# A language-model tower on one core: token mixing ahead of the token values at a sequence's end, three maxima moved into the next sequence's first steps, value and attention blocks in other banks

## The chip, the cores and the metric

The kernel runs on one core of one Trainium2 chip. Five engines work side by side: TensorE (PE) multiplies, with its weight loads in a row of their own (PEld), VectorE (DVE), ScalarE (ACT), GpSimd (POOL) and SyncE (SP), which issues the DMAs. They meet through semaphores. The metric is the time of one execution on the device in microseconds; less is better.

## The reference, cut to what matters

Four sequences (B = 4) of 512 tokens, width 256, 16 heads of 16. Each sequence goes through a token-mixing layer, attention with a layer norm ahead of it, and a feed-forward part.

```python
e = one_hot(idx, 256)
K = (pos_embd @ e) @ Wk.T;  Q = e @ Wq.T            # pos_embd: lower triangular Toeplitz of v
h = tril(Q @ K.T) @ (e @ Wv.T) + 0.001               # token mixing
q, k, v = layernorm(h) @ qkv_w.T + qkv_b             # 16 heads
h = h + softmax(q @ k.T / 4) @ v @ out_w.T + out_b
h = h + ffn(layernorm(h))                            # 256 -> 1024 -> 256, exact gelu, low-rank terms
```

## The kernel before

Everything is kept on the core and done sequence by sequence; each engine has its own instruction stream, written out by hand, and a prologue in front of a loop over the sequences (b = 0 to 2, then the last one). Fp32 products are done in split form: each factor has a high part (`_h`) and a low part (`_l`, what the high part leaves), and three products make one. So nearly each result in PSUM is read twice: ScalarE copies the high part, then VectorE subtracts it from the bank for the low part. PSUM has eight banks of 128 x 512, and all of the order is a matter of which bank is free.

Attention of one sequence has 16 steps (`STEPS`), four for each of four groups of heads (`NG`); a step s has four blocks i. For each there are:

- a *score* (line 1038, `scores_for_max`): q by k into a bank given by `max_bank`, of which VectorE takes the row maxima (line 689, `max_of`; semaphore `reduced`). There are 64 of them in a sequence, numbered 0 to 63. `turn_max` (line 1045) transposes the 16 maxima of a group, ScalarE and VectorE split them (`max_high`, `max_low`), and SyncE stacks them as two more rows of q (`stack_max`, semaphore `max_in`).
- an *attention block* (line 1106, `scoresT_block`): k by q with the maxima subtracted, into a bank given by `scoresT_bank`, of which ScalarE makes the exponential (line 502, `exped`). It needs the exponential three blocks before it; with four banks (from block `WIDE` on) the one four before it.
- at the end of a step the *weighing* of the values by the exponentials of the step before (line 1119, `weigh_values`), into bank 6.

The scores run ahead of the attention blocks. The first 24 (`LEAD`) of a sequence are issued before its first step: 20 (`FFN_MAX`) beside the feed-forward part of the sequence before, four at that sequence's end. The other 40 stand in the loop, one with each attention block (`more_scores`), in the first step two each with blocks 2 and 3.

At the end of a sequence's loop body TensorE also does the token layer's first products for the sequence after the next one: the query products (`qg_product`, line 936; ScalarE copies them out at line 423), the token *values* (`ev_product`, line 954; copies at line 428, semaphore `ev_made`) and the *mixing* by the Toeplitz matrix (`mix_product`, line 944; ScalarE at 432, VectorE's low part at 613, semaphores `mix_h` and `mix_l`). The mixing reads a one-hot matrix that GpSimd builds (line 398, semaphore `hot_made`). Mixing products use banks 2 and 3, the values banks 0 to 3, and the first attention blocks banks 0 to 2, so the third attention block and the first score (bank 3) of the new sequence wait for `mix_l`. Line 1344 (`z_turned`) and line 1361 (`LOW_SUM`) are the last pieces of the feed-forward part.

In steps 10 to 13 (`ATT_STEP`) the token layer's attention products of the next sequence (`att_product`, line 918) stand between the attention blocks, in banks 3 and 4 in turn (`ATT`), so the third waits for the low part (`att_l`, line 625) of the first and the fourth for that of the second. The last sequence has none. In step 6 the scores of the fourth group of heads begin (number 48); their stacks are loaded by six DMAs that SyncE issues once attention block 15 is done (`k_rows`, `q_rows`).

`keep_busy` are fillers: matmuls without use between the prologue's scores.

## Time and profile before

| | us |
|---|---|
| timed runs, median | 516.54 |
| timed runs, all three | 518.81, 516.54, 513.04 |
| the profiled execution, its own time | 518.24 |
| the profiled execution, span from first to last instruction | 516.5 |
| around the span (518.24 - 516.5) | 1.7 |

The profile is one execution. Its times count from the span's start. A matmul's recorded duration is longer than the distance to the next one, since they are pipelined: distances between starts tell what one costs. "Idle before" in brackets is the engine's idle time ahead of a row and the instruction that ended it. The granted clock (PEclk) is 1.00 at 2.4 GHz and 0.50 at 1.2 GHz. The profile has three seams between sequences; each begins for our purpose at the transposes of line 1344.

### The profile page before, as it was taken

To read this page: it belongs to the slowest core of one execution; us is meant where nothing else is said; L and a number is where in the kernel's file an instruction comes from. 1 tells how busy PE (TensorE), PEld (TensorE's weight loads), DVE (VectorE), ACT (ScalarE), POOL (GpSimd) and SP (SyncE) were. 2 spreads that over 40 slices of the span, in tenths; PEclk is the share of its full clock that TensorE was granted. 3 is DMA by queue.
4 is the path that set the end of the run, shared out by engine and by line. 5 is a ranking of instruction groups with operands and counts; after the bars stand their busy time and mean duration, and the time that the engine had idled before them with its cause. 6 is when DMAs were issued, how large, how long until landed. Compare 5 with 4: busy or idle time off the path is not lost.

```text
span 516.5 us, 8240 instructions
## 1 busy us (share of the span) xinstructions
PE 482.6 (93%) x2676; PEld 333.0 (64%) x2676; DVE 329.5 (64%) x698; ACT 280.3 (54%) x501; POOL 63.6 (12%) x88
## 2 busy tenths in 40 slices
PE   4998899999999999999999999999999999997895
PEld 2976465566778855566778864566778864535694
DVE  3673867744867958735767968835767967814524
ACT  6765046665453456666443466666443466683450
POOL 4127000001200320001110320001110320001200
PEclk9999859999999979999999999999999999999998
DMA  7436024000340234000260044000350144000001
GB/s 224 174 48 76 22 41 63 1 3 22 69 55 2 40 63 62 1 1 3 66 73 0 23 79 62 1 1 13 65 64 0 30 75 63 3 1 2 0 1 41
DMA packets 14837, 21.12 MB, mean 41 GB/s; under 512 B 3169, under 2 KB 7137, under 8 KB 14817
## 3 DMA queue, kind: packets, MB, share of 16 engines
q1 hardware_dynamic: 14816, 20.87, 22.4%
q8 instruction: 11, 0.18, 0.2%
q14 instruction: 10, 0.07, 0.1%
HBM read 5.92 MB, written 2.10 MB: 16 GB/s over the span
## 4 chain that ended last, share of the span: by engine, by line
PE 76%; DVE 7%; DMA 5%; ACT 5%; issue 3%; SPq 3%; POOL 1%; DVEq 1%; ACTq 0%; POOLq 0%
PE bank L1106 11%; PE bank L1038 11%; PE bank L1119 10%; PE bank L1272 9%; PE bank L1281 9%; PE bank L918 6%; DMA q_stack<-qk_l 4%; PE bank L1019 4%; PE bank L944 3%; DVE row_max L689 3%; PE bank L936 2%; PE bank L954 2%; PE bank L1194 2%; PE bank L1002 1%; SPq L269 1%
## 5 line engine op out<-in xcount | busy, mean ns | idle before, releaser
L689 DVE TENSOR_REDUCE row_max<-bank 128x1 f32<-128x512 f32 x256 | 165.0, 685 | 46.7 <-PE bank L1038 45.4
L502 ACT ACTIVATE probs<-bank 128x512 f32<-128x512 f32 x256 | 138.7, 601 | 77.5 <-PE bank L1106 76.9
L1038 PE MATMUL bank<-k_stack,q_stack 80*128 80x512 f32 x256 | 109.7, 432 | 5.9 <-DVE tokT_l L613 2.1
L1106 PE MATMUL bank<-q_stack,k_stack 98*128 98x512 f32 x256 | 102.1, 438 | 0.1
L1106 PEld LDWEIGHTS bank<-q_stack,k_stack 98*128 98x128 f32 x256 | 47.2, 196 | 59.4 <-ACT probs L502 39.0
L1119 PE MATMUL bank<-probs,v_ext 128*32 128x512 f32 x512 | 69.8, 618 | 0.7 <-ACT probs L502 0.7
L1038 PEld LDWEIGHTS bank<-k_stack,q_stack 80*128 80x128 f32 x256 | 50.4, 198 | 29.4 <-DVE row_max L689 14.6
L1281 PE MATMUL bank<-w_h,hot 128*128 128x272 f32 x256 | 56.9, 289 | 0.0
L360 POOL TENSOR_TENSOR rstd<-var_eps,minus_half 128x2 f32<-128x2 f32 x16 | 11.7, 729 | 273.7 <-DVE var_eps L640 273.7
L1281 PEld LDWEIGHTS bank<-w_h,hot 128*128 128x128 f32 x256 | 43.6, 189 | 0.5
L1281 PE MATMUL bank<-w_l,hot 128*128 128x272 f32 x128 | 36.9, 288 | 0.0
L547 ACT ACTIVATE probs<-bank,b_col 128x512 f32<-128x512 f32 x32 | 21.8, 682 | 23.9 <-PE bank L1276 23.9
L541 ACT ACTIVATE hot<-probs 128x512 fp32r<-128x512 f32 x32 | 20.2, 633 | 21.0 <-PE bank L1281 20.5
L858 DVE TENSOR_TENSOR hot<-probs,hot 128x512 fp32r<-128x512 f32 x32 | 21.9, 685 | 15.0 <-PE bank L1281 11.5
L445 ACT ACTIVATE qk_h<-bank,qk_bias 128x512 fp32r<-128x512 f32 x16 | 10.9, 689 | 27.7 <-PE bank L1019 27.7
L1281 PEld LDWEIGHTS bank<-w_l,hot 128*128 128x128 f32 x128 | 24.2, 189 | 2.3
L394 POOL TENSOR_TENSOR h<-h,b_row 128x256 f32<-128x256 f32 x16 | 11.4, 740 | 107.5 <-PE bank L1281 88.5
L1272 PE MATMUL bank<-xT_h,w_h 128*128 128x512 f32 x64 | 21.6, 413 | 2.6 <-ACT xT_h L440 1.4
L1119 PEld LDWEIGHTS bank<-probs,v_ext 128*32 128x32 f32 x512 | 10.2, 109 | 19.6 <-issue 8.8
L1272 PE MATMUL bank<-xT_h,w_l 128*128 128x512 f32 x64 | 22.0, 395 | 0.0
L667 DVE TENSOR_TENSOR xT_l<-bank,xT_h 128x512 fp32r<-128x512 f32 x16 | 10.6, 686 | 17.4 <-ACT xT_h L440 17.4
L1272 PE MATMUL bank<-xT_l,w_h 128*128 128x512 f32 x64 | 19.7, 399 | 0.0
(177 smaller groups left out, 768.0 us busy)
## 6 DMA issues: line engine op xcount, KB each, us to landing
k_stack<-qk_h SPq DMA_DIRECT2D x32, 128.0 KB, 3.9
q_stack<-qk_h SPq DMA_DIRECT2D x32, 128.0 KB, 5.0
k_stack<-qk_l SPq DMA_DIRECT2D x16, 128.0 KB, 4.4
q_stack<-qk_l SPq DMA_DIRECT2D x16, 128.0 KB, 5.3
out_dram<-h SPq DMA_DIRECT2D x16, 128.0 KB, 3.8
probs<-in_idx_dram SPq DMA_DIRECT2D x5, 256.0 KB, 3.3
probs<-in_wqkvT_dram SPq DMA_DIRECT2D x1, 768.0 KB, 6.6
probs<-in_w2T_dram SPq DMA_DIRECT2D x1, 768.0 KB, 8.8
```

What stands on the lines that cost most here:

```text
L502: act.activation(probs_ring[:, s % PROBS, i, :], bank[scoresT_bank(n)], ACT.Exp, scale=float(HD) ** -0.5).then_inc(S["exped"], 1)
L541: act.activation(hidT[0][:, k % RING_H, :], gelu[:, k % GELUS, :], ACT.Copy).then_inc(S["hid_h"], 1)
L547: act.activation(gelu[:, k % GELUS, :], bank[UP[k % 3]], ACT.Gelu, bias=b1_col[:, k:k + 1])\
L689: dve.reduce_max(row_max[:, g % 2, at:at + 1], bank[max_bank(n, first)], axis=AX.X)\
L858: dve.tensor_tensor(hidT[1][:, k % RING_L, :], gelu[:, k % GELUS, :], f32(hidT[0][:, k % RING_H, :]), ALU.subtract).then_inc(S["hid_l"], 1)
L918: last = pe.matmul(out, lhs(a, k), rhs(c, k), start=(n == 0), stop=(n == len(passes) - 1))
L1019: last = pe.matmul(bank[QK[n]], wqkvT[a][:, k, P * f:P * (f + 1)], tokT[c][:, k, :], start=(k == 0 and a == 0 and c == 0), stop=(k == ND - ...
L1038: pe.matmul(bank[max_bank(n, first)], q_stack[0:80, g % SLOTS, at + P * i:at + P * (i + 1)], k_stack[0:80, g % SLOTS, at:at + T], start=Tr ...
L1106: pe.matmul(bank[scoresT_bank(n)], k_stack[0:STK, g % SLOTS, T * i + P * kb:T * i + P * (kb + 1)], q_stack[0:STK, g % SLOTS, T * i:T * (i ...
L1119: last = pe.matmul(bank[6][VW * i:VW * (i + 1), :], v_ext[:, kb, GH * g + i, :], probs_ring[:, s % PROBS, i, :], start=(kb == 0), stop=(kb ...
L1272: pe.matmul(bank[UP[k % 3]], w1[a][:, j, P * k:P * (k + 1)], xT[c][:, j, :], start=(n == 0), stop=False)
L1281: last = pe.matmul(bank[SUM[i]][:, 0:WX], hidT[a][:, k % (RING_H, RING_L)[a], P * i:P * (i + 1)], w2[c][:, k, :], start=(k == 0 and n == 0 ...
```

## The change

1. At the end of a sequence's loop body TensorE does the two mixing products ahead of the four value products, the second query product split around the first mixing product; ScalarE copies in that order. The values go to banks 0, 1, 6 and 7 (`EV`), the last after the output's sums have been read (`out_made`). The prologue keeps banks 0 to 3 (`EV_ZERO`).
2. `LEAD` goes from 24 to 21: three scores, with their maxima, leave the end (in the prologue with their fillers) and stand in the loop. The first steps have now 5 scores each (steps 0 to 2, the fifth with block 3), and all later score banks are 3, 4 and 5 in turn. In step 6 (`STACK`) the first block has no score and the last has two.
3. The first attention block waits for the first value copy, the second for the second; the first score waits for `mix_l` and `qk_l`. The weighing of step 0 no longer waits for maxima.
4. The attention products go to banks 3, 4, 5, 3 and their sums to 4, 3. The fourth waits for the low part of the first alone. Four banks for attention blocks begin at block 48 instead of 44 (`NARROW`), in another turn.
5. VectorE makes the one-hot of the sequence after next ahead of `max_low`, and `low2` ahead of `qk_low` 2.

What stands in a row on TensorE between the value or mixing products and the new sequence's first scores, before (L944 mixing, `tokT_l` behind `mix_l`; L1106 attention blocks, L1038 scores):

```order
L944 MATMUL bank3<-toep_l,hot 128x256
L944 MATMUL bank3<-toep_l,hot 128x128
L1378 REGISTER_ALU
L1378 COMPARE_AND_BRANCH
L1106 MATMUL bank0<-q_stack,k_stack 128x512 [waits max_in0]
L1106 MATMUL bank1<-q_stack,k_stack 128x512
L1106 MATMUL bank2<-q_stack,k_stack 128x512 [waits mix_l]
L1038 MATMUL bank3<-k_stack,q_stack 128x512 [waits reduced,mix_l]
L1038 MATMUL bank4<-k_stack,q_stack 128x512 [waits reduced]
L1106 MATMUL bank0<-q_stack,k_stack 128x512 [waits exped]
```

and in the changed kernel (L952 values, L1104 attention blocks, L1036 scores):

```order
L952 MATMUL bank7<-wvT_h,hot 128x256 [waits out_made]
L952 MATMUL bank7<-wvT_h,hot 128x256
L952 MATMUL bank7<-wvT_l,hot 128x256 x2
L1375 REGISTER_ALU
L1375 COMPARE_AND_BRANCH
L1104 MATMUL bank0<-q_stack,k_stack 128x512 [waits max_in0,ev_made]
L1036 MATMUL bank3<-k_stack,q_stack 128x512 [waits reduced,qk_l,mix_l]
L1104 MATMUL bank1<-q_stack,k_stack 128x512 [waits ev_made]
L1036 MATMUL bank4<-k_stack,q_stack 128x512 [waits reduced]
L1104 MATMUL bank2<-q_stack,k_stack 128x512
```

The values stand last now, and the first score has moved from behind the third attention block to behind the first.

On TensorE at the end of step 1 and in step 2, where the second group's maxima are transposed, before (L1119 weighing, L1045 transpose):

```order
L1119 MATMUL bank6<-probs,v_ext 32x512 [waits exped,reduced]
L1119 MATMUL bank6<-probs,v_ext 32x512 x3
L1106 MATMUL bank2<-q_stack,k_stack 128x512 [waits exped]
L1038 MATMUL bank5<-k_stack,q_stack 128x512 [waits stack_in2,reduced]
L1106 MATMUL bank0<-q_stack,k_stack 128x512 [waits exped]
L1038 MATMUL bank3<-k_stack,q_stack 128x512 [waits reduced]
L1045 MATMUL bank7<-one_r,row_max 16x128 [waits reduced]
```

and in the changed kernel (L1115 weighing, L1043 transpose):

```order
L1115 MATMUL bank6<-probs,v_ext 32x512 [waits exped]
L1115 MATMUL bank6<-probs,v_ext 32x512 x3
L1104 MATMUL bank2<-q_stack,k_stack 128x512 [waits exped]
L1036 MATMUL bank4<-k_stack,q_stack 128x512 [waits reduced]
L1104 MATMUL bank0<-q_stack,k_stack 128x512 [waits exped]
L1036 MATMUL bank5<-k_stack,q_stack 128x512 [waits stack_in2,reduced]
L1043 MATMUL bank7<-one_r,row_max 16x128 [waits reduced]
```

Before, the two scores of this piece are numbers 32 and 33, now 31 and 32; the transpose needs the maxima of 0 to 31 in both.

The diff:

```diff
@@ -29,11 +29,12 @@
 SLOTS = 3
 MG = GH * NT
 FFN_MAX = MG + 4
-LEAD = MG + 8
+LEAD = FFN_MAX + 1
 ONE_BANK = 12
 STEPS = NG * NT
 ATT_STEP = 10
-NARROW = 11
+STACK = 6
+NARROW = 12
 WIDE = GH * NARROW
 LAST = STEPS - 2
 GELUS = 4
@@ -164,9 +165,10 @@
         bank = [pb(f"bank{n}", [P, T])[:, :] for n in range(8)]
 
 
-        QG, EV, MIX = (0, 1, 0, 1), (0, 1, 2, 3), (2, 3)
+        QG, EV, MIX = (0, 1, 0, 1), (0, 1, 6, 7), (2, 3)
         ATT_FIRST, TOK_FIRST, EV_FIRST, MIX_FIRST = (4, 5, 6, 7), (0, 1), (0, 1, 0, 1), (0, 1)
-        ATT, TOK = (3, 4, 3, 4), (3, 4)
+        EV_ZERO = (0, 1, 2, 3)
+        ATT, TOK = (3, 4, 5, 3), (4, 3)
         TOK_TURN, ATT_TURN, FFN_TURN = (3, 4), (7, 6), (0, 1)
         QK, V, PROJ = (3, 4, 2, 3), (7, 6), (0, 1, 2, 5)
         ODD, EVEN, LOW1, LOW2 = 5, 5, 7, 4
@@ -179,11 +181,11 @@
                 return 4 + n % 3
             if n < FFN_MAX:
                 return 5 if n < ONE_BANK else 4 + n % 2
-            return 5 + n % 2 if n < LEAD else 3 + n % 3
+            return 5 if n < LEAD else 3 + n % 3
 
         def scoresT_bank(n):
 
-            return n % 3 if n < WIDE else (2, 0, 1, 5)[(n - WIDE) % 4]
+            return n % 3 if n < WIDE else (0, 1, 2, 5)[(n - WIDE) % 4]
 
         idx_in = sem("idx_in")
         cols_in = sem("cols_in")
@@ -459,7 +461,7 @@
             tok_queries(first)
             for j in range(ND):
                 mix_high(first, j)
-            tok_values(first)
+            tok_values(first, EV_ZERO)
             def att_high(wait, k, banks):
                 wait("att_masked", k + 1)
                 act.activation(att[0][:, tri[k]:tri[k] + T - P * k], bank[banks[k]][:, P * k:T], ACT.Copy)\
@@ -557,9 +559,9 @@
                 if more:
                     qk_high(wait_next, 3)
                     tok_queries(seq_waits(act, b, 2))
-                    tok_values(seq_waits(act, b, 2))
                     for j in range(ND):
                         mix_high(seq_waits(act, b, 2), j)
+                    tok_values(seq_waits(act, b, 2))
 
             with act.Fori(0, B - 1) as b:
                 sequence(b, True)
@@ -878,28 +880,24 @@
                     dve.tensor_tensor(h[:, i, :], bank[SUM[i]][:, 0:D], h[:, i, :], ALU.add)\
                         .then_inc(S["sum_added"], 1)
                 if more:
-                    max_low(wait_next, 0)
                     dve.wait_ge(idx_in, b * 16 + 48)
                     for j in range(ND):
                         one_hotT(j)
-                    qk_low(wait_next, 2)
+                    max_low(wait_next, 0)
                 wait("low2_h", 1)
                 dve.tensor_tensor(low2[32:64, :], bank[LOW2][32:64, :], f32(low2[32:64, :]), ALU.subtract)\
                     .then_inc(S["low2_l"], 1)
                 if more:
+                    qk_low(wait_next, 2)
                     max_of(wait_next, FFN_MAX)
                     qk_low(wait_next, 3)
-                    max_of(wait_next, FFN_MAX + 1)
                 for half in range(2):
-                    if more and half:
-                        max_of(wait_next, FFN_MAX + 2)
                     wait("sum_added", 2 * half + 2)
                     wait("low_sum", half + 1)
                     two = h[:, 2 * half:2 * half + 2, :]
                     dve.tensor_tensor(two, bank[LOW_SUM[half]].rearrange("p (n d) -> p n d", n=2), two, ALU.add)\
                         .then_inc(S["out_made"], 1)
                 if more:
-                    max_of(wait_next, LEAD - 1)
                     for j in range(ND):
                         mix_low(seq_waits(dve, b, 2), j)
 
@@ -958,8 +956,8 @@
 
             def att_product(wait, k, banks):
                 wait("mix_l", ND)
-                if banks is ATT and k >= 2:
-                    wait("att_l", k - 1)
+                if banks is ATT and k == NT - 1:
+                    wait("att_l", 1)
                 split_product(bank[banks[k]][:, P * k:T], lambda a, j: mixT[a][:, j, P * k:P * (k + 1)],
                               lambda c, j: qgT[c][:, j, P * k:T], ND).then_inc(S["att_sum"], 1)
 
@@ -987,7 +985,7 @@
             for i in range(NT):
                 if i >= ND:
                     first("mix_l", i - 1)
-                ev_product(first, i)
+                ev_product(first, i, EV_ZERO)
             for k in range(NT):
                 att_product(first, k, ATT_FIRST)
             first("ev_made", NT)
@@ -1110,8 +1108,6 @@
                 def weigh_values(s):
 
                     g, kb = s // NT, s % NT
-                    if s == 0:
-                        wait("reduced", LEAD)
                     wait("exped", GH * (s + 1))
                     if kb == 0 and g >= 1:
                         wait("attT_made", g)
@@ -1154,7 +1150,6 @@
                         if (s, i) == (ATT_STEP + 1, 3):
                             att_product(wait_next, 3, ATT)
                         if (s, i) == (ATT_STEP + 2, 3):
-                            wait_next("att_l", 3)
                             for n in (0, 1):
                                 tok_product(wait_next, n, TOK)
                         if (s, i) == (ATT_STEP + 3, 1):
@@ -1172,13 +1167,18 @@
                 for s in range(STEPS):
                     g, kb = s // NT, s % NT
                     for i in range(GH):
-                        if (s, i) == (0, 2):
-                            wait_next("mix_l", 1)
+                        if s == 0 and i < 2:
+
+
+                            wait_next("ev_made", i + 1)
+                        if more and (s, i) == (ATT_STEP + 2, 3):
+                            wait_next("att_l", 3)
                         scoresT_block(s, i)
-                        if (s, i) == (0, 2):
+                        if (s, i) == (0, 0):
                             wait_next("mix_l", ND)
-                        if s or i >= 2:
-                            more_scores(1 if s else 2)
+                            wait("qk_l", 4)
+                        if s < LAST:
+                            more_scores(2 if i == 3 and s in (0, 1, 2, STACK) else 0 if (s, i) == (STACK, 0) else 1)
                         if s >= LAST and i == 2:
                             weigh_values(s - 1)
                         between(s, i)
@@ -1348,14 +1348,10 @@
 
                     wait_later = seq_waits(pe, b, 2)
                     qk_product(3)
-                    wait_next("max_l", 1)
-                    scores_for_max(b, 1, FFN_MAX)
                     wait_later("hotT_made", ND)
                     wait("sum_added", 2)
                     tok_queries(wait_later, 0)
                 wait("sum_added", NT)
-                if more:
-                    scores_for_max(b, 1, FFN_MAX + 1)
                 wait("low2_l", 1)
                 for i in range(NT):
                     last = pe.matmul(bank[LOW_SUM[i // 2]][:, D * (i % 2):D * (i % 2 + 1)],
@@ -1363,17 +1359,18 @@
                     if i % 2:
                         last.then_inc(S["low_sum"], 1)
                 if more:
-                    tok_queries(wait_later, 1)
-                    scores_for_max(b, 1, FFN_MAX + 2)
+                    wait_next("max_l", 1)
+                    scores_for_max(b, 1, FFN_MAX)
+                    qg_product(wait_later, 1, 0)
+                    wait_next("qk_l", 3)
+                    mix_product(wait_later, 0)
+                    qg_product(wait_later, 1, 1)
+                    wait_next("qk_l", 4)
+                    mix_product(wait_later, 1)
                     for i in range(NT):
-                        if i >= ND:
-                            wait_next("qk_l", i + 1)
+                        if i == NT - 1:
+                            wait("out_made", 2)
                         ev_product(wait_later, i)
-                        if i == 1:
-                            scores_for_max(b, 1, LEAD - 1)
-                    for j in range(ND):
-                        wait_later("ev_made", ND + j + 1)
-                        mix_product(wait_later, j)
 
             with pe.Fori(0, B - 1) as b:
                 sequence(b, True)
```

## Rows read from the trace of the kernel before

**Rows 1.** The page: busy us and count of TensorE; its granted clock in 40 slices.
```profile
PE 482.6 (93%) x2676; PEld 333.0 (64%) x2676; DVE 329.5 (64%) x698; ACT 280.3 (54%) x501; POOL 63.6 (12%) x88
...
PEclk9999859999999979999999999999999999999998
```

**Rows 2.** The waits: engine, line, waited for; us in total, times, longest.
```profile
PEld bank L1038 <- DVE row_max L689: 14.6, 41, 1.1
...
PE bank L1038 <- DVE tokT_l L613: 2.1, 3, 0.7
...
PE bank L1038 <- DMA q_stack<-qk_l: 1.7, 4, 0.5
```

**Rows 3.** TensorE's timeline, second seam: start us, us, engine, line, what [idle before].
```profile
299.71 0.85 PE L944 MATMUL bank<-toep_h,hot 128*128 128x512 f32 x4 [0.22 <-ACT ev_pool L428]
...
302.30 0.91 PE L1106 MATMUL bank<-q_stack,k_stack 98*128 98x512 f32 x3
303.95 0.73 PE L1038 MATMUL bank<-k_stack,q_stack 80*128 80x512 f32 x2 [0.74 <-DVE tokT_l L613]
304.52 0.39 PE L1106 MATMUL bank<-q_stack,k_stack 98*128 98x512 f32 x1
304.75 0.98 PE L1038 MATMUL bank<-k_stack,q_stack 80*128 80x512 f32 x2
...
308.05 1.06 PE L1119 MATMUL bank<-probs,v_ext 128*32 128x512 f32 x8
```

**Rows 4.** VectorE's, ScalarE's and GpSimd's timelines at the same seam.
```profile
303.13 0.69 DVE L613 TENSOR_TENSOR tokT_l<-bank,tokT_h 128x512 fp32r<-128x512 f32 x1 [0.58 <-ACT tokT_h L432]
304.48 4.88 DVE L689 TENSOR_REDUCE row_max<-bank 128x1 f32<-128x512 f32 x8 [0.67 <-PE bank L1038]
...
297.86 2.28 ACT L428 ACTIVATE ev_pool<-bank 128x512 fp32r<-128x512 f32 x4 [0.34 <-PE bank L954]
...
291.17 4.20 POOL L398 TENSOR_SCALAR hot<-iota_free,idx_now 128x256 fp32r<-128x256 f32 x4
```

**Rows 5.** TensorE's timeline: first and second seam's ends; step 6 of the second.
```profile
173.55 0.60 PE L1344 MATMUL bank<-one_r,attT 128*80 128x128 f32 x4
...
206.46 0.49 PE L1106 MATMUL bank<-q_stack,k_stack 98*128 98x512 f32 x1
...
291.65 0.60 PE L1344 MATMUL bank<-one_r,attT 128*80 128x128 f32 x4
...
321.88 0.49 PE L1106 MATMUL bank<-q_stack,k_stack 98*128 98x512 f32 x1
322.83 0.47 PE L1038 MATMUL bank<-k_stack,q_stack 80*128 80x512 f32 x1 [0.45 <-DMA q_stack<-qk_l]
```

**Rows 6.** Windows: busy us (count) of each engine, then PEclk, DMA share, GB/s.
```profile
173.50:206.40 32.90, 31.86 (x153) 19.42 (x151) 23.95 (x41) 21.21 (x40) 6.59 (x8) 0.90 0.40 65
291.60:321.80 30.20, 29.15 (x153) 17.92 (x151) 23.59 (x41) 20.86 (x40) 6.59 (x8) 1.00 0.44 71
...
62.00:75.00 13.00, 12.64 (x34) 7.80 (x33) 10.14 (x16) 4.57 (x8) 0.00 (x0) 0.50 0.32 61
```

**Rows 7.** TensorE's timeline, the transpose of maxima in step 2, second seam.
```profile
310.10 0.28 PE L1045 MATMUL bank<-one_r,row_max 128*16 128x128 f32 x1
```

**Rows 8.** TensorE's timeline in front of the loop and in its first steps.
```profile
63.12 0.80 PE L1038 MATMUL bank<-k_stack,q_stack 80*128 80x512 f32 x1 [0.36 <-DVE row_max L689]
...
73.87 1.77 PE L1119 MATMUL bank<-probs,v_ext 128*32 128x512 f32 x8
```

**Rows 9.** TensorE's timeline around the fourth attention product, second sequence.
```profile
226.00 0.64 PE L1106 MATMUL bank<-q_stack,k_stack 98*128 98x512 f32 x2
226.94 0.33 PE L918 MATMUL bank<-xT_h,tokT_h 128*128 128x128 f32 x1 [0.30 <-DVE hot L625]
```

**Rows 10.** ScalarE's and TensorE's timelines in step 11 of the last sequence.
```profile
453.92 4.20 ACT L502 ACTIVATE probs<-bank 128x512 f32<-128x512 f32 x8 [0.43 <-PE bank L1106]
...
454.51 1.06 PE L1119 MATMUL bank<-probs,v_ext 128*32 128x512 f32 x8
```

## The prediction

> **What bounds the kernel now.** I read the page first. TensorE is busy for 93% of the span, and the row of the granted clock has two places below full speed, near 60 us and near 190 us [rows 1]. So the end is set by TensorE's work, its idle gaps and its clock. The change takes no matmul of the loop away (in front of the loop it drops three fillers), so it can only win gaps, clock, or the time of a wait. The table of waits names three that it touches [rows 2]: score blocks (L1038) that wait for a bank which VectorE's row maxima (L689) have not read yet (14.6 us in 41 waits, all in the weight-load column, so only partly lost), score blocks that wait for the low part of the token mixing (tokT_l, 2.1 us in 3), and one that waits for a stack's DMA (1.7 us in 4).
>
> I then read TensorE in order of time at the seam between two sequences; rows 3 are the second of three seams. Three losses are visible. The mixing products start at 299.71 after 0.22 us of idle for a copy of the token values. They end at 302.30, and the new sequence issues three attention blocks (L1106) within 0.7 us, but the fourth row starts only at 303.95: it waits for VectorE's tokT_l, whose last row ends at 303.13 + 0.69 = 303.82 [rows 4]. From there VectorE sets the pace: eight maxima in 4.88 us, 0.60 apart and 0.68 long, while TensorE could issue a score and an attention block in 2 x 0.235 = 0.47. The first weighing of values (L1119) starts at 308.05, 5.75 us after the first attention block. With nothing to wait for, the blocks follow at 0.235, as from 304.52 to 304.75.
>
> **The clock.** The first seam has the same instructions but is longer: from the transposes of L1344 to the 25th attention block it is 206.46 - 173.55 = 32.91 us, the second 321.88 - 291.65 = 30.23 [rows 5]. The granted clock of those stretches is 0.90 and 1.00 [rows 6]. So one stretch at the lower level (1.2 GHz) cost 2.7 us. TensorE had been through the gaps just described before it fell. In front of the loop the clock is at 0.50 from 62 to 75 us as well [rows 6].
>
> **The change part by part.** The sum is made against the profiled execution's 518.24 us; the three timed runs are 513.04 to 518.81 with a median of 516.54, so the profile lies 1.7 above the median.
>
> *Up to the first attention block.* Three of four scores leave the sequence's end (3 x 0.235 = 0.70), and the 0.22 of waiting for the values goes, because the mixing now follows two query products, whose copies on ScalarE are older. Against that stands one more restart of about 0.1 after a wait (the two scores from 303.95 take 0.57 to the next block, not 0.47). The block starts 0.85 earlier. What could take it back is the one-hot matrix that the mixing reads: GpSimd builds it from 291.17 to 295.37 [rows 4]; the first mixing product would now start about 4.5 us after 291.65, at 296.1, so 0.7 of slack is left. The value products' four copies (2.28 us [rows 4]) now stand ahead of the first exponential. They begin about when the second of four value products starts, and end some 0.9 us after the first attention block. The fourth attention block, which needs the first exponential, is then about 0.1 late, beside the pace of VectorE.
>
> *The first two steps.* The wait for tokT_l (0.95 from slot to start [rows 3]) is gone: it is ready about 0.5 us before the first score now. But ten maxima, not eight, are issued in these steps, and with three banks a score waits for the maximum three before it. The tenth score therefore starts after the seventh maximum: first score 0.235 after the first attention block, 0.43 until its maximum starts, 6 x 0.60, 0.68 and 0.07, then 0.34 to the weighing: 5.35 us in place of 5.75, a gain of 0.40. One score less has been issued by then, which is given back in the third step: 0.24.
>
> *A new wait in the third step.* The transpose of the maxima (L1045) needs 32 of them. Now it stands behind score 32 with score 31 just two blocks ahead; before, score 31 was a weighing ahead and the transpose started at once, at 310.10 [rows 7]. Score 31's maximum ends 0.43 + 0.68 = 1.11 us after the score's start, and the transpose's slot comes 3 x 0.235 = 0.70 after it: with 0.1 of signalling it waits 0.5. Behind it in TensorE's queue is everything; nobody else hides it. Bounds: 0 if VectorE's start is the same as in a filled step, 0.7 if its queue of three maxima is longer. I take 0.5.
>
> A seam gives 0.85 + 0.40 - 0.24 - 0.50 = 0.51, three of them 1.5 us. From both sides: nothing at all, or 1.0 each without the new wait.
>
> *Into the first sequence.* From score 20 at 63.12 to the weighing at 73.87 TensorE has 12 scores, 4 fillers and 8 attention blocks in 10.75 us at 0.43 each, at half clock [rows 8]. Now it has 11, 1 and 8: 8.6 us, the weighing at about 71.8. When the clock comes back at 74.6, TensorE is about 1.4 us of full-clock work further; less 0.24 for the score still to come and part of the new wait I take 0.8 (0 to 1.8).
>
> *Step seven.* The score that waits for the third stack's DMA starts at 322.83, 0.95 after the attention block ahead of it [rows 5], where 0.34 is the rule. The change puts a second attention block ahead of it: 0.24 of the wait is filled, four times: 1.0 (0 to 1.0).
>
> *Attention products.* The fourth starts at 226.94, while the two blocks ahead of it began at 226.00 and take 0.47 [rows 9]: it waits for the low part of the second, whose bank it shared, idle 0.30 and later by about 0.45 in all. In the new banks it waits for the first alone, which comes a whole product earlier. Three times 0.45 is 1.35 (0 to 1.35).
>
> *Step twelve.* One step more runs on three banks instead of four. In the first three sequences attention products lie between. In the last ScalarE has no gap there (eight exponentials in 4.20 us [rows 10]): the fourth block must wait for the end of the step's first exponential, at 454.5, where the weighing started at 454.51, and ScalarE then runs dry for about 0.4. Cost 0.4 (0 to 0.6).
>
> Sum: -1.5 - 0.8 - 1.0 - 1.35 + 0.4 = -4.25 us, which is 514.0 with the clock as profiled. The gaps of the first seam shrink from about 1.5 us to pieces of 0.1 to 0.5, so I expect it to keep its clock: 2.7 less, 511.3 us. That is 7.0 under the profile, 5.2 or 1.0% under the median.
>
> **A rule that speaks against it.** The traces show one low stretch in three like seams, so small gaps can go with it. The Trainium skill, in "TensorE: Matmul & The Clock Gate", section "A second HAM failure mode: psum-queue depth-cycling", says that short idles between groups of matmuls that cycle through PSUM banks can make the clock swing between its levels. The new order keeps that cycling, on three banks and now for ten maxima. By that rule the 2.7 us would come at more seams instead of going. The one seam in three agrees as far as it goes; no run yet says which part of the seam does it.
>
> **The rivals.**
> - *One seam still falls.* For it: same instructions, one in three before; against: the 0.95 gap is gone. Time 514.0.
> - *The lead is eaten by VectorE.* The first two steps and the transpose together wait for maxima as long as TensorE came earlier: no gain at seams and in front of the loop, 511.3 + 1.5 + 0.8 = 513.6. For it: ten maxima at 0.60 are 6.0 us, against 4.2 of TensorE's 18 blocks; against: the sum above has that pace in it.
> - *The first stretch of low clock goes too.* It lasted 13 us at half speed, so at most 6.5 us, 504.8, more likely 507 to 509. Against: it holds by 62 us, and the first instruction that is changed comes behind score 20 at 63.12 [rows 8]. For: the fastest run was 5.2 below the profile.
> - *Slower: the clock falls at every seam.* The place is the bank-paced first two steps and the new wait behind them. Priced at 2.7 for each: 514.0 + 2 x 2.7 = 519.4; with stretches as long as that in front of the loop, up to 6.5 each, 530.8. It decides from the third low stretch on: one gives 514.0, two 516.7 (the median of before), three 519.4.
>
> **How the numbers follow.** Forecast 511.3 (own range 509.3 to 512.8): 44%. One seam falls: 22%. Lead eaten: 12%. First stretch gone: 12%. Slower: 10%, half of it by over 1%. A measurement here tells about 1% from no change; 1% under the median is 511.4, in the middle of the forecast's own range. So faster by over 1%: a bit over half of 44 plus 12 plus some of the clock's luck, 48%; within 1%: 45%; slower by over 1%: 7%. The range is 507.0 to 517.5: it takes in the unknown terms at their good ends and the cases with one or two low stretches, and leaves out the rest.
>
> **What would show it.** At each seam: mixing products without idle ahead of them, the first attention block 0.85 us earlier from L1344, 5.35 us from it to the weighing, a wait of about 0.5 ahead of the maxima's transpose in the third step, 0.7 instead of 0.95 ahead of the third stack's score, no idle ahead of the fourth attention product, and 29.7 us from L1344 to the 25th block at clock 1.00. Wrong would be: a granted clock under 1.00 at a seam, a mixing product waiting for GpSimd's one-hot, or a transpose that waits a microsecond.

## The result and the profile after

The changed kernel takes 510.78 us (median of 6 runs, 509.76 to 511.48) against 516.48 for the kernel before it (6 runs beside them, 513.04 to 518.81). The ratio is 0.989, 95% interval 0.986 to 0.993. Its profiled execution took 511.24 us with a span of 509.5, where that of before took 518.24 with 516.5: 7.0 us less.

The page, busy time of the engines and granted clock, to be read beside [rows 1]:

```profile
PE 479.4 (94%) x2673; PEld 333.5 (65%) x2673; DVE 331.7 (65%) x698; ACT 280.4 (55%) x501; POOL 62.7 (12%) x88
...
PEclk9999959999999999999999999999999999999898
```

The digit below 9 near 190 us is gone, the one near 65 us has stayed, and a new 8 stands near 475 us. The waits of the changed kernel (engine, line, waited for; us in total, times, longest), beside [rows 2]:

```profile
PEld bank L1036 <- DVE row_max L691: 15.6, 47, 1.1
...
PEld bank L1043 <- DVE row_max L691: 4.5, 5, 1.5
...
PE bank L1036 <- DMA q_stack<-qk_l: 0.8, 4, 0.2
```

No score waits for tokT_l any more, the four waits for the stack's DMA have shrunk from 1.7 to 0.8 us, and the transpose of the maxima (L1043) waits for VectorE: the new wait. The second seam on TensorE, beside [rows 3, 5, 7]:

```profile
286.51 0.60 PE L1344 MATMUL bank<-one_r,attT 128*80 128x128 f32 x4
...
289.75 0.39 PE L1036 MATMUL bank<-k_stack,q_stack 80*128 80x512 f32 x1
289.98 0.63 PE L934 MATMUL bank<-hot,g_mat_h 128*128 128x512 f32 x2
...
295.35 0.39 PE L1104 MATMUL bank<-q_stack,k_stack 98*128 98x512 f32 x1
...
300.77 1.07 PE L1115 MATMUL bank<-probs,v_ext 128*32 128x512 f32 x8
...
302.58 0.40 PE L1036 MATMUL bank<-k_stack,q_stack 80*128 80x512 f32 x1
303.29 0.28 PE L1043 MATMUL bank<-one_r,row_max 128*16 128x128 f32 x1 [0.30 <-DVE row_max L691]
...
315.38 0.73 PE L1104 MATMUL bank<-q_stack,k_stack 98*128 98x512 f32 x2
316.32 0.47 PE L1036 MATMUL bank<-k_stack,q_stack 80*128 80x512 f32 x1 [0.20 <-DMA q_stack<-qk_l]
```

The stages are the differences of such starts. The windows (us, TensorE's busy time and count, granted clock, DMA share, GB/s), beside [rows 6]:

```profile
62.00:75.00 13.00, 12.63 (x33) 0.51 0.33 62
173.30:202.10 28.80, 28.38 (x153) 1.00 0.46 74
286.50:315.40 28.90, 28.49 (x154) 1.00 0.46 74
```

| Stage | before, us | after, us | change | predicted |
|---|---|---|---|---|
| start of the program to the transpose of maxima ahead of the loop | 58.77 | 59.78 | +1.01 | 0 |
| from there to the 25th attention block of the first sequence | 29.61 | 29.26 | -0.35 | -0.8 |
| second and third seam, L1344 to the 25th block | 30.23, 30.19 | 28.87, 28.86 | -1.36, -1.33 | -0.51 each |
| first seam | 32.91 | 28.82 | -4.09 | -0.51 and -2.7 of clock |
| 25th to 41st block, four times | 13.46 to 13.52 | 13.23 to 13.27 | -0.23 to -0.26 | -0.24 each |
| 41st block to the weighing behind the fourth attention product, three times | 7.79, 7.80 | 7.17 to 7.23 | -0.63, -0.57, -0.56 | -0.45 each |
| last sequence, 45th block to the weighing behind it | 1.12 | 1.61 | +0.49 | +0.4 |
| last sequence, from the last weighing to the last L1344 | 42.90 | 44.37 | +1.47 | 0 |

The rows add up to -6.9 of the 7.0. The first row lies ahead of everything that was changed; such starts differ by 2 us between executions of the kernels here (58.4 to 60.7).

### The profile page after: what moved, and what is told of

It reads as the page before. It is cut to its first block, busy times and chain, and to the rows that moved or that the text cites. A ratio compares the mean times of both kernels' runs of the same rounds, so it can differ in the third digit from the quotient of the medians.

```text
span 509.5 us, 8218 instructions
## 1 busy us (share of the span) xinstructions
PE 479.4 (94%) x2673; PEld 333.5 (65%) x2673; DVE 331.7 (65%) x698; ACT 280.4 (55%) x501; POOL 62.7 (12%) x88
## 4 chain that ended last, share of the span: by engine, by line
PE 75%; DVE 8%; DMA 5%; ACT 4%; issue 3%; SPq 3%; POOL 1%; DVEq 1%; POOLq 0%
PE bank L1104 11%; PE bank L1115 10%; PE bank L1272 10%; PE bank L1036 9%; PE bank L1281 9%; PE bank L916 6%; DVE row_max L691 4%; DMA q_stack<-qk_l 4%; PE bank L1017 4%; PE bank L942 2%; PE bank L934 2%; PE bank L952 2%; PE bank L1194 2%; PE bank L1000 1%; SPq L271 1%
## 5 line engine op out<-in xcount | busy, mean ns | idle before, releaser
L1036 PE MATMUL bank<-k_stack,q_stack 80*128 80x512 f32 x256 | 107.4, 428 | 2.8 <-DVE row_max L691 0.9
L1104 PE MATMUL bank<-q_stack,k_stack 98*128 98x512 f32 x256 | 102.2, 435 | 0.3 <-ACT probs L504 0.2
L1104 PEld LDWEIGHTS bank<-q_stack,k_stack 98*128 98x128 f32 x256 | 46.8, 194 | 58.8 <-ACT probs L504 38.8
L1115 PE MATMUL bank<-probs,v_ext 128*32 128x512 f32 x512 | 69.1, 612 | 0.7 <-ACT probs L504 0.7
L1036 PEld LDWEIGHTS bank<-k_stack,q_stack 80*128 80x128 f32 x256 | 50.0, 195 | 26.6 <-DVE row_max L691 15.6
L1115 PEld LDWEIGHTS bank<-probs,v_ext 128*32 128x32 f32 x512 | 10.1, 108 | 18.5 <-ACT probs L504 12.4
```

The lines of the kernel that those rows point to most:

```text
L1036: pe.matmul(bank[max_bank(n, first)], q_stack[0:80, g % SLOTS, at + P * i:at + P * (i + 1)], k_stack[0:80, g % SLOTS, at:at + T], start=Tr ...
L1104: pe.matmul(bank[scoresT_bank(n)], k_stack[0:STK, g % SLOTS, T * i + P * kb:T * i + P * (kb + 1)], q_stack[0:STK, g % SLOTS, T * i:T * (i ...
L1115: last = pe.matmul(bank[6][VW * i:VW * (i + 1), :], v_ext[:, kb, GH * g + i, :], probs_ring[:, s % PROBS, i, :], start=(kb == 0), stop=(kb ...
```

## The experiments

Twelve kernels in four sets (1 to 4, 5 to 8, 9 and 10, 11 and 12), each set on a chip of its own. Times are medians of 5 to 12 runs; beside them 11 to 23 runs of the kernel before, whose medians were 517.46, 516.53, 517.57 and 517.02 us. So between sets the ratios to it compare, and microseconds only to about 1.

**1. The banks of the attention products alone.**

```diff
 (kernel before)
-NARROW = 11
+NARROW = 12
-ATT, TOK = (3, 4, 3, 4), (3, 4)
+ATT, TOK = (3, 4, 5, 3), (4, 3)
... (the turn of the four banks and the place of the wait for att_l 3 as in the change)
-if banks is ATT and k >= 2: wait("att_l", k - 1)
+if banks is ATT and k == NT - 1: wait("att_l", 1)
```

> This is the kernel before with one part of the change alone: the banks of the attention and token products, the wait of the fourth attention product for the low part of the first instead of the second, and one step more on three banks. Theory (the bank wait is lost time that nothing gives back later): the idle time ahead of the weighing behind the fourth attention product goes, 7.80 us from the 40th attention block to that weighing become 7.17, three times, and the 44th block of the last sequence pays 0.4 to 0.5 once: 3 x -0.63 + 0.45 = -1.4 us against the kernel before, a ratio of 0.997. Rival (what is won there is waited off at the next handover): the stretch from that weighing to the transposes at the sequence's end grows by the same 0.6, and the time is the one of before or up to 0.5 us more.

Measured: 516.43 against 517.46 us, ratio 0.998 (0.996 to 1.001). The time alone does not tell it from nothing. Its trace does (second sequence, TensorE; the last line is the first half of the weighing):

```profile
222.95 0.64 PE L1106 MATMUL bank<-q_stack,k_stack 98*128 98x512 f32 x2
223.43 0.23 PE L918 MATMUL bank<-xT_h,tokT_h 128*128 128x128 f32 x1
...
224.14 0.64 PE L1119 MATMUL bank<-probs,v_ext 128*32 128x512 f32 x4
```

The product starts 0.48 after the blocks with no idle, where it took 0.94 [rows 9]. The stage is 7.22 us three times for 7.79, and from that weighing to the sequence's end it takes 63.87 for 63.91: nothing is given back. The first seam is 32.9 us here too, at clock 0.90.

**2. The mixing behind the values again, scores left where the change put them.**

```diff
 (changed kernel, TensorE; ScalarE's copies in the same order)
                     qg_product(wait_later, 1, 0)
-                    wait_next("qk_l", 3)
-                    mix_product(wait_later, 0)
                     qg_product(wait_later, 1, 1)
-                    wait_next("qk_l", 4)
-                    mix_product(wait_later, 1)
                     for i in range(NT):
                         if i == NT - 1:
                             wait("out_made", 2)
                         ev_product(wait_later, i)
+                    wait_next("qk_l", 3)
+                    mix_product(wait_later, 0)
+                    wait_next("qk_l", 4)
+                    mix_product(wait_later, 1)
```

> This is the changed kernel with the order at the sequence's end alone put back: four token values first, then both mixing products, on TensorE and in ScalarE's copies; the scores and maxima stay moved. Theory (the order gives the larger part of the seam's gain): the wait for the low part of the mixing comes back behind three attention blocks, about 1.2 us a seam (8.84 us from the transposes to the first attention block stay within 0.3, the wait is 0.9 to 1.3 right behind it), so +3 to +4 us against the changed kernel, 514 to 515, and the clock may fall at a seam again, 2.7 more. Rival (the gain came from the three scores that left the end): within 0.5 us of the changed kernel, 510.8 to 511.3. A third: VectorE's pace of ten maxima covers the wait, since the first weighing needs the tenth maximum anyway; then T0 to the weighing grows by less than half of the wait, +1 to +2 us.

Measured: 518.34 us, ratio 1.001 (0.999 to 1.003): the whole gain is gone. The theory gave +3 to +4 us, and 2.7 more for a low stretch, so 517.7 at most. TensorE at its first seam, and windows of its second and third (all engines' busy times, then the clock):

```profile
183.67 0.45 PE L1104 MATMUL bank<-q_stack,k_stack 98*128 98x512 f32 x1
185.42 0.49 PE L1036 MATMUL bank<-k_stack,q_stack 80*128 80x512 f32 x1 [1.30 <-DVE tokT_l L615]
```

```profile
289.70:322.80 33.10, 31.26 (x154) 19.87 (x151) 24.34 (x42) 20.91 (x40) 6.18 (x8) 0.90 0.40 64
407.20:438.00 30.80, 28.99 (x153) 18.03 (x151) 23.99 (x42) 20.88 (x40) 6.22 (x8) 1.00 0.44 70
```

The wait of 1.3 is behind one block now, since one score per block follows at once. All ten maxima start after it, so the way from the first block to the weighing is 7.0 us for 5.4, and the one to the first block 9.35 for 8.84. A seam is 30.8 to 31.0 for 28.85 us, and the second has a low stretch again.

**3. The transpose of the maxima one block later.**

```diff
 (changed kernel, TensorE and ScalarE)
-if i == 1 and kb == 2 and g + 1 < NG:
+if i == (1 if g else 2) and kb == 2 and g + 1 < NG:
```

> This is the changed kernel with the transpose of the 32 maxima, and ScalarE's copy of its result, one attention block later in the third step. Theory (the 0.3 us of idle ahead of it are lost to all of TensorE's queue): the transpose starts in its slot and each of the four sequences is 0.25 to 0.5 us shorter, -1.0 to -1.9 us against the changed kernel, about 509.3. Rival (the wait only moves: the next score waits for the same row maximum's bank, or ScalarE's copy is late for the low part that VectorE makes next): no change within 0.3 us.

Measured: 507.4 us, ratio 0.980 (0.977 to 0.983). TensorE, second seam:

```profile
301.14 0.39 PE L1036 MATMUL bank<-k_stack,q_stack 80*128 80x512 f32 x1
301.38 0.28 PE L1043 MATMUL bank<-one_r,row_max 128*16 128x128 f32 x1
```

The transpose now stands one block later and in its slot, 0.24 behind the score. From the first weighing to the 25th block it is 14.18 for 14.6 us, 0.42 less (0.33 in the last sequence), and about the same once more in front: 1.6 us, the theory. The rest of the gain is no stretch of low clock near 475 us (42.92 us from the last weighing for 44.37) and the program's start.

**4. Fillers in front of the loop.**

```diff
 (changed kernel)
                 scores_for_max(0, 0, n, True)
                 keep_busy(7, 1)
+                keep_busy(7, 1, 192)
+            keep_busy(7, 3)
             turn_max(first, 0)
+            keep_busy(7, 3)
...
-                keep_busy(7, 1)
+                keep_busy(7, 5 if n == LEAD - 2 else 1)
```

> This is the changed kernel with more filler products ahead of the loop (192 columns more behind each of the first scores, three on either side of the transpose of the maxima, five behind the score ahead of the first attention block), so that TensorE has less idle between 56 and 62 us. Theory (the stretch of granted clock 0.50 from 62 to 75 us begins after the idle time in front of the loop): the stretch goes, the 8.94 us from score 20 to the first weighing become about 5.5 and the 15.91 from there to the 25th attention block about 14.6, so -4.4 us against the changed kernel, about 506.5. Rival (the clock falls there whatever the fillers do, or some us later): 0, or up to +1.5 us where fillers stand ahead of scores that VectorE waits for.

Measured: 506.91 us, ratio 0.980 (0.976 to 0.983), clock 0.993 to 0.996 in its five runs. Windows:

```profile
56.00:64.00 8.00, 7.66 (x34) 1.00 0.01 4
62.00:75.00 13.00, 12.18 (x49) 1.00 0.33 62
```

The stretch is gone. The 25th block is at 85.87 for 89.04, 3.2 us earlier, though the transpose ahead of the loop is 0.7 later; from that transpose on it is 25.4 us for 29.3. Experiment 8, with the same fillers, has its transpose at 58.69, so the later start belongs to the scatter of starts and not to the fillers. The other 1.5 is the stretch near 475 us, absent here too.

**5. The changed kernel once more.**

> This is the changed kernel itself once more, with a second profile. Theory (the stretches of low granted clock belong to the kernel's own rhythm): 510 to 511.5 us, low from 62 to 75 us and again near 472 to 478 us as in its first profile. Rival (where the clock falls is chance from execution to execution): the stretch near 475 is absent and the time is 1.5 us lower, 509.3, or one lies at a seam instead, 512 to 514.

Measured: 510.81 us, 509.93 to 511.97, ratio 0.988 (0.984 to 0.993), clock 0.979 or 0.980 in every run. The low stretch near 475 us is absent; there is one at 360 us instead:

```profile
360.00:368.00 8.00, 6.78 (x34) 0.79 0.64 94
```

The same window of the first profile has 1.00. Both lie at one place of the program, the entrance of the feed-forward part, in the third sequence here and in the last one there (first profile, TensorE):

```profile
470.17 0.33 PE L1000 MATMUL bank<-one_r,xn 128*128 128x128 f32 x1 [0.72 <-ACT xn L530]
470.66 0.77 PE L1000 MATMUL bank<-one_r,xn 128*128 128x128 f32 x5 [0.16 <-ACT xn L530]
471.77 1.19 PE L1272 MATMUL bank<-xT_h,w_h 128*128 128x512 f32 x2 [0.34 <-ACT xT_h L442]
472.76 1.05 PE L1272 MATMUL bank<-xT_h,w_l 128*128 128x512 f32 x2
```

TensorE idles 0.72, 0.16 and 0.34 us there, and then two products of 512 columns take 0.99 us from start to start; at clock 1.00 two take 0.47. Both of the theories named the wrong thing: neither a fixed time nor chance along the whole program, but one place of four.

**6. The three scores back at the end, in the new order.**

```diff
 (changed kernel)
-LEAD = FFN_MAX + 1
+LEAD = FFN_MAX + 4
...
                     mix_product(wait_later, 0)
                     qg_product(wait_later, 1, 1)
+                    scores_for_max(b, 1, FFN_MAX + 1)
                     wait_next("qk_l", 4)
                     mix_product(wait_later, 1)
+                    scores_for_max(b, 1, FFN_MAX + 2)
...
+                    scores_for_max(b, 1, LEAD - 1)
...
-more_scores(2 if i == 3 and s in (0, 1, 2, STACK) else ...)
+more_scores(2 if (s, i) == (STACK, 3) else ...)
```

> This is the changed kernel with the three scores and maxima of the next sequence back at the end of the sequence before (24 of them lie ahead, as before the change), in the new order: one behind the second query product, one behind the last mixing product, one behind the last values; a new step then has one score per attention block from the first on. Theory A (the order won the time, the move of the scores to the first steps costs): from the transposes to the first attention block 8.84 grows to 9.5 to 9.9, from there to the first weighing 5.42 shrinks to 4.4 to 4.8, and from the weighing to the 25th block 14.61 becomes 13.83, since the transpose of maxima waits for nothing: 28.1 us a seam instead of 28.87, -0.7 three times, about -2.3 us against the changed kernel; in front of the first sequence three more scores and fillers give back 0 to 1.5. Theory B (moving the scores won it, since each score alone among other products costs 0.33 and not 0.235): 8.84 grows to 10.1 or more and the sum of the seam is 29.5 or more, +2 us against the changed kernel.

Measured: 510.81 us, ratio 0.988 (0.983 to 0.992), the same as the changed kernel. TensorE, second seam (L1347, L1107, L1118, L1046 are the L1344, L1104, L1115, L1043 above):

```profile
287.90 0.38 PE L1347 MATMUL bank<-one_r,attT 128*80 128x128 f32 x2
...
297.77 0.49 PE L1107 MATMUL bank<-q_stack,k_stack 98*128 98x512 f32 x1
...
302.18 0.64 PE L1118 MATMUL bank<-probs,v_ext 128*32 128x512 f32 x4
...
304.23 0.28 PE L1046 MATMUL bank<-one_r,row_max 128*16 128x128 f32 x1
...
316.00 0.73 PE L1107 MATMUL bank<-q_stack,k_stack 98*128 98x512 f32 x2
```

9.87, 4.41 and 13.82 us: 28.1 a seam for 28.87, theory A. But in front of the loop, at half clock, the three scores cost more: from the transpose at 58.72 to the 25th block at 91.12 it is 32.4 for 29.3 us. So the move of the scores is a loss of 0.7 at each seam and a gain of 3 in front, which is why the two kernels take the same time.

**7. Four banks from block 44 in the last sequence.**

```diff
 (changed kernel; the waits for the exponentials and for the last maxima follow)
+if not more: return n % 3 if n < WIDE - GH else (2, 0, 1, 5)[(n - WIDE + GH) % 4]
 return n % 3 if n < WIDE else (0, 1, 2, 5)[(n - WIDE) % 4]
```

> This is the changed kernel with the last sequence alone on four banks from its 44th attention block, as before the change. Theory (a bank fewer in step eleven costs what it showed): the 1.61 us from the 44th block to the weighing of step ten go back to 1.12, -0.49 us once and nothing else. Rival (ScalarE's exponentials set the end of the last sequence, so that the blocks only wait elsewhere): the stretch from that weighing to the last one grows from 12.07 to 12.5, and the time stays.

Measured: 508.25 us, ratio 0.983 (0.979 to 0.988), on the chip where the changed kernel had 510.81. TensorE, last sequence:

```profile
443.18 1.20 PE L1107 MATMUL bank<-q_stack,k_stack 98*128 98x512 f32 x4
444.31 1.06 PE L1118 MATMUL bank<-probs,v_ext 128*32 128x512 f32 x8
```

1.13 us for 1.61, and 12.07 from there to the last weighing as before: the theory, 0.5 us. Of the other 2 us, 1.5 go with a low stretch at a feed-forward entrance, which this profile lacks. Whether that is chance or the edit's doing is open.

**8. Experiments 3, 4 and 7 together.**

> This is the changed kernel with three edits together: the transpose of the maxima one block later, the fillers in front of the loop, and four banks from block 44 in the last sequence. If they add up: 4 x -0.4 (transpose), -3.2 (the stretch of low clock in front), -0.5 (banks) are -5.3 us, 505.5, and 504.0 where the stretch near 475 us is absent too. If the clock falls elsewhere instead: each stretch gives back 1.5 to 3 us, 506 to 508.

Measured: 504.33 us (503.18 to 504.65), ratio 0.975 (0.971 to 0.979). The parts add up to within 0.3 us of the 504.0 forecast for runs without a low stretch at an entrance. The profile has one low stretch, clock 0.79 from 132 to 140 us, at the feed-forward entrance of the first sequence (beside the program's last microseconds, where TensorE has next to nothing to do).

**9. The order of 6 with the fillers of 4 and the banks of 7,** and two banks for the last scores in front of the loop.

> This is the changed kernel with the three scores back at a sequence's end in the new order (the transpose of the maxima then needs no move), the fillers in front of the loop, four banks from block 44 in the last sequence, and two banks in place of one for the last scores ahead of the loop. If the parts add up: a seam of 28.1 us where the kernel with all three earlier edits has 28.4, three times -0.35; in front of the first sequence three scores and fillers more at 0.6 each (+1.8) against 1.8 less from the first attention block to the 25th; the rest as there: 503.3 us against its 504.3. Rival: the scores in front cost more than they spare later, 504 to 506, or the clock falls somewhere in the middle for longer, 506.

Measured: 505.08 us (502.63 to 507.02), ratio 0.975 (0.972 to 0.978). Seams are 28.1, 28.1 and 27.9 us at 1.00. The stretch in front came back in part (0.79 from 64 to 72 us), and two entrances fell:

```profile
134.00:142.00 8.00, 7.49 (x34) 0.79 0.87 124
464.00:472.00 8.00, 6.35 (x30) 0.79 0.00 0
```

The sum said 503.3, the rival 504 to 506: the time is the rival's. It is no faster than experiment 8 (0.975 both).

**10. The kernel before with the fillers of 4.**

> This is the kernel before with the same fillers in front of the loop as the changed kernel had in its run with fillers, nothing else. Theory A (at a seam the clock falls because of that seam's own idle time): the stretch in front goes, -2 to -4 us, and in some execution or at some seam of the profile a low stretch of the old kind (2.7 us) still shows; 513 to 514.5. Theory B (the low stretch at the first seam followed from the one in front of the loop, or from where the program stood in time): both go, -5 us and more, 511 to 512, and the clock is 0.99 or more in every run.

Measured: 517.51 us for 517.57, ratio 0.999 (0.997 to 1.001), though its clock is 0.987 to 0.993 in 12 runs where the kernel before had 0.974 to 0.986. Windows of its first seam and of a feed-forward entrance:

```profile
173.60:203.80 30.20, 29.16 (x153) 1.00 0.44 71
```

```profile
250.00:258.00 8.00, 6.78 (x34) 0.79 0.56 86
```

All three seams are 30.2 us at clock 1.00, in the old order. The stretch in front is shorter (0.79 from 64 to 72 us). But two feed-forward entrances fall, 1.6 us each, and the transpose ahead of the loop is 1.7 us later, which is inside the scatter of starts. Neither theory gave the time: in this profile the low stretches stand at other places, and nothing was won.

**11. Fillers at the feed-forward entrance.**

```diff
 (changed kernel)
+                def rest_ready(j, i):
+                    if i == 1:
+                        if j == 0:
+                            keep_busy(UP[0], 2)
+                        wait("h_normed", 2)
+                    elif i:
+                        wait("rest_normed", i - 1)
...
-                    turn(..., lambda i: wait("h_normed", 2) if i == 1 else i and wait("rest_normed", i - 1))
+                    turn(..., lambda i: rest_ready(j, i))
+                keep_busy(UP[0], 1)
```

> This is the changed kernel with three filler products a sequence at the entrance of the feed-forward part: two in TensorE's 0.72 us of idle among the transposes of the normalised rows, one in the 0.34 ahead of the first product behind them. The short stretch of clock 0.79 to 0.81 began there in every profile that had one. Theory (the idle time at that place lets the clock fall, in one sequence of the four): no stretch below 1.00 is left but the one in front of the loop, the mean clock is 0.983 in every run where the changed kernel has 0.979 to 0.981, and the time is 1.5 us lower, 509.3. Rival (the place is chance, or the fillers are late themselves): 510.8, or +0.2 for each sequence, 511.6.

Measured: 508.86 us (508.40 to 510.79), clock 0.981 to 0.984, ratio 0.987 (0.984 to 0.990). TensorE at the entrance of the last sequence:

```profile
468.21 0.71 PE L1049 MATMUL bank<-toep_h 128*128 128x512 f32 x2
...
469.29 0.33 PE L1000 MATMUL bank<-one_r,xn 128*128 128x128 f32 x1 [0.26 <-ACT xn L530]
469.78 0.76 PE L1000 MATMUL bank<-one_r,xn 128*128 128x128 f32 x5 [0.17 <-ACT xn L530]
```

```profile
62.00:75.00 13.00, 12.64 (x34) 0.51 0.32 61
468.00:476.00 8.00, 7.47 (x41) 1.00 0.00 0
```

The idle of 0.72 is 0.26, no entrance falls in this profile, and the stretch in front is the only one left ahead of the program's end. The microseconds are 1.9 fewer than the changed kernel's, the ratio only 0.1 to 0.2% lower on another chip, inside both intervals. The clock of 0.983 in every run did not come: two of the six runs, 510.21 and 510.79 us, have 0.981, as the changed kernel has, and are 1.3 us and more longer than the rest. Experiments 3, 4 and 7 had no fall at an entrance either, without these fillers. So the theory is neither shown nor refuted.

**12. Kernel 9 with the fillers of 11.**

> This is the earlier kernel with 24 scores ahead, fillers in front of the loop and four banks at the last sequence's end, with the fillers at the feed-forward part's entrance too. That kernel's profile had the clock below 1.00 at two such entrances and, for some us, in front of the loop, and its runs spread from 502.6 to 507.0. Theory: the entrances keep the clock, 1.5 us for each fall less, and what is left is the stretch in front: 502.6 to 504, spread under 2 us. Rival (its slow runs come from the stretch in front of the loop alone): median 504 to 505 and the same spread.

Measured: 503.13 us (502.24 to 505.81), ratio 0.975 (0.972 to 0.979), the lowest median here, 14 us under the kernel before on its chip. Its profile has clock 1.00 from 62 to 75 us and 0.997 over the span; five of its six runs have 0.997, three of six did without these fillers. The sixth, 505.81 us, has 0.992, so a low stretch can still come. The spread of 3.6 us is wider than the theory's 2.

## Why the prediction came out as it did

511.3 us was forecast, and 510.78 measured. The signs and places hold except for one stretch of low clock, but the sum is that near because errors offset each other. By the stages, without the low stretches and the program's start, the change gave 6.7 us where 4.25 was worked out. A low stretch and a later start took 2.5 back.

**Up to the first attention block: the mis-sized term.** -0.85 was worked out, -1.81 is measured (10.65 to 8.84). The three scores are 0.70 as said. The rest, 1.1, was put at the recorded idle of 0.22 less 0.1. It stands in the row of the weight loads (PEld), which the prediction did not read for this stage. Before, second seam, the weight loads and then three rows of TensorE's matmuls:

```profile
293.81 0.30 PEld L936 LDWEIGHTS bank<-hot,g_mat_h 128*128 128x128 f32 x2 [0.38 <-DVE hot L571]
295.19 0.53 PEld L1361 LDWEIGHTS bank<-ev_pool 80*128 80x128 f32 x4 [0.38 <-DVE ev_pool L887]
297.09 0.30 PEld L954 LDWEIGHTS bank<-wvT_h,hot 128*128 128x128 f32 x2 [0.42 <-ACT xT_h L423]
299.71 0.70 PEld L944 LDWEIGHTS bank<-toep_h,hot 128*128 128x128 f32 x4 [0.42 <-ACT ev_pool L428]
```

```profile
296.71 0.39 PE L1038 MATMUL bank<-k_stack,q_stack 80*128 80x512 f32 x1
297.09 0.50 PE L954 MATMUL bank<-wvT_h,hot 128*128 128x256 f32 x2
297.43 0.40 PE L954 MATMUL bank<-wvT_l,hot 128*128 128x256 f32 x2
```

Four times a weight load waits for another engine. Its matmul then starts with it, where elsewhere the load is 0.1 to 0.2 us ahead, and the next matmul follows after 0.34 instead of 0.235. Start to start the four places cost 0.20, 0.20, 0.25 and 0.47 us more than their slots, 1.1 together, though TensorE's own row shows idle time at the last alone. In the changed kernel no load waits between L1344 and the first attention block, and the rows follow at 0.23 (289.75, 289.98). A score among other products is not dear in itself: that one and the one at 298.15 before have their slot, 0.23 and 0.24, to the next start.

The first two waits are for VectorE: its one-hot (L571) and its `low2` (L887). Part 5 of the change put both ahead of other work, and the prediction gave that part no term; it is worth 0.4 at this seam. Both waits are gone in experiments 2 and 6 too. The other two waits, for ScalarE's copies, went with the order of mixing and values. No run changed VectorE's order alone. From L1344 to the first attention block, in the new VectorE order, the mixing ahead of the values gives 0.5 (9.35 in experiment 2, 8.84) and the three scores 1.0 (9.87 in experiment 6, 8.84). The feared wait for GpSimd's one-hot did not come.

**The first two steps** gained 0.33 (0.40 predicted): 5.42 us, where the pace of VectorE's ten maxima gave 5.35.

**The new wait** is there: 0.30 of idle, the start 0.47 after the slot (0.5 predicted). With the score given back, the stage to the 25th block is 0.78 longer (0.74 predicted). Experiment 3 takes 0.4 of it away.

**What the seam's parts are worth** was read wrongly: both halves of the edit, the order and the move of the scores, were taken to help. From L1344 to the 25th block, at clock 1.00:

| | three scores at the end | three scores in the first steps |
|---|---|---|
| mixing behind the values | 30.2 (before) | 30.8 to 31.0 (experiment 2) |
| mixing ahead of them | 28.1 (experiment 6) | 28.85 (changed) |

The lower row and the right column compare like with like. The kernel before differs from its neighbours also in VectorE's order, in the values' banks and in where the first scores stand. So with the scores moved the order gives 2.1 us, and in the new order the move takes 0.7 back: what it spares up to the first block returns as VectorE's ten maxima and the wait at the transpose. It pays only in front of the loop, 3 us at half clock (experiment 6).

**Into the first sequence:** -0.8 predicted, -0.35 measured. The first weighing comes 1.75 us earlier after the transpose (13.35 for 15.10), but at half clock that is only 0.9 us of work at full clock, where 1.4 was counted (the 2.1 us that the prediction itself had would be 1.0); and 0.78 of it goes to the third step's score and wait as at the seams, where only a part was.

**Step seven** held to 0.02 (-0.24 forecast, -0.23 to -0.26; 316.32 is 0.94 after the first of two blocks, with 0.20 of idle). **The attention products** gave 0.56 to 0.63 each for 0.45, alone as together, and no later wait ate it. **Step twelve** cost 0.49 for 0.4, and experiment 7 gave 0.48 of it back. TensorE and ScalarE in the changed kernel's last sequence, beside [rows 10]:

```profile
444.45 0.96 PE L1104 MATMUL bank<-q_stack,k_stack 98*128 98x512 f32 x3
445.63 0.49 PE L1104 MATMUL bank<-q_stack,k_stack 98*128 98x512 f32 x1 [0.22 <-ACT probs L504]
446.06 1.06 PE L1115 MATMUL bank<-probs,v_ext 128*32 128x512 f32 x8
```

```profile
444.98 2.06 ACT L504 ACTIVATE probs<-bank 128x512 f32<-128x512 f32 x4 [0.43 <-PE bank L1104]
```

**The clock.** That the first seam would keep it was right, and its 2.7 us came (4.09 less the 1.36 of the others). The reason given is only partly borne out. In ten profiles with the new order all 30 seams are at 1.00; in the four with the old one 3 of 12 seams fell, in experiment 2 with a wait of 1.3 there. But experiment 10 kept all three in the old order, gaps and all, once the front was filled. So smaller gaps go with a kept clock; that they alone decide is not shown. The Trainium skill, in "TensorE: Matmul & The Clock Gate", section "A second HAM failure mode: psum-queue depth-cycling", tells of another kernel whose clock swings between its levels, from short idles between groups of matmuls that cycle through PSUM banks. The prediction took from it a rule by which more seams would fall; the traces do not agree, as this cycling on three banks ran through 30 seams without a fall.

What the prediction did not see is a low stretch at another place, +1.47 us: the feed-forward entrance. Its idle time is in the trace of before as well, and it was not looked at, since no part of the change touches it.

The rivals: no seam fell, VectorE did not eat the lead, the first low stretch stayed, and nothing fell at every seam. The stretch in front was taken to be out of reach; it was out of this change's reach, but more fillers remove it (experiment 4, 3.2 us), though in the kernel before the same fillers won no time (experiment 10).

## What to carry to other kernels

Read the row of the weight loads too before pricing a stretch of TensorE: at the seam here four late operands cost 1.1 us, of which its matmul row showed 0.22 as idle. The distance of starts, against the slot of each product, shows it. Split an edit with two halves in a two-by-two table before keeping both: here one half gave 2.1 us and the other took 0.7, and a third part, VectorE's order, had no experiment. And scores that only feed the maxima should be ahead of the first step as far as VectorE's pace demands, since those moved behind it showed at the first thing that needed them all; in front of the loop, at half clock, the three cost 3 us more there than they spared.

## What was not expected of the hardware

TensorE's granted clock falls for about 13 us at 0.50 in front of the loop (in experiment 1, which has no added fillers, it was over by 69 us), 2.7 us' worth at a seam, and 1.3 to 1.6 us' worth at a feed-forward entrance (windows of 8 us at 0.79), where the engine had idled 0.72, 0.16 and 0.34 us within 2 us. In the twelve profiles without fillers there 8 of 48 entrances fell, in the two with fillers none of 8; at the rate of 8 in 48, none of 8 would come by chance about one time in four. Which one falls changes from execution to execution of one kernel (experiment 5). In experiment 10 two entrances fell where the kernel before had none; whether the filled stretch in front brought them is not shown. What picks the place stays open.
